# A spectral convolution block: four of sixteen group-sum pieces moved to ScalarE, and another order for the opening of its inverse part

### What does this kernel compute?

```python
# x: 8 samples x 128 channels x 64 latitudes x 128 longitudes, float32
def reference(x, ...):
    return x + block(group_norm(x, G=32))       # groups of 4 channels, over all pixels

def block(x):
    y = ln_channels(x, ln1_g, ln1_b)
    xf = sht(y)                                 # rfft over longitude, Legendre sums over latitude
    yf = einsum('bihw,oihw->bohw', xf[:, :, :32, :32], w_spec_r + 1j * w_spec_i)
    y = isht(pad(yf))                           # inverse Legendre, then irfft
    y = gelu(y + conv1x1(x, skip_w, skip_b))
    z = ln_channels(y, ln2_g, ln2_b)
    z = conv1x1(gelu(conv1x1(z, fc1_w, fc1_b)), fc2_w, fc2_b)
    return gelu(y + z)
```

### What was edited?

Forward part: the statistics of columns 2048 to 4095 of each sample are taken by ACT, as sums of the values and of their squares (four passes over 1024 columns, behind the copies of steps 1 to 4). DVE keeps 12 of 16 pieces, two a step, and joins both with two more small instructions. The averaging matrix takes twice its value.

Opening of the inverse part: the first sample's rows of the last four chunks go from tile to tile (`straight_rows`); chunks 12 to 14 are kept in a tile that has come free, and all samples' rows of the four chunks are stored to DRAM later (`s_rest`), from ACT's queue. The inverse matmuls of chunks 12 to 14 stand ahead of the last piece of the last product, and the spectrum of chunks 0 to 14 is parked and its first quarter turned without waiting for chunk 15, whose rows are stored and turned by themselves from ACT's queue. The skip products of the first two steps stand ahead of the wait for `z_t`, in banks of their own. The inverse matmuls of the second sample begin at step 2, not at step 1. One piece of the fourth weight slot is loaded earlier, and the pieces of the last weights are cut at other places.

```diff
-STATS = (3, 2, 3, 3, 3, 2)
+STATS = ((0, 1), (2, 3), (8, 9), (10, 11), (12, 13), (14, 15))
+SHARED = (4 * 512, 8 * 512)
...
+LAST_PIECES = ((0, 8), (8, 20), (20, 28), (28, TERMS))
...
+        def last_chunk_rows():
+
+            per = LAT // 2 // TURNS
+            return (z_t[CHUNKS - 1:128:CHUNKS, 0:per * C].rearrange("p (n o) -> p n o", o=C),
+                    scratch[0].rearrange("(n a j o) -> a n j o", a=8, j=CHUNKS, o=C)[:, 0:per, CHUNKS - 1, :])
+
         def product_rows(b, r, j0, j1):
 
             return yt[64 * r:64 * r + TERMS, j0:j1, :], spec_y[b + B * r, j0:j1, :, :].rearrange("j t o -> t j o")
 
+        def product_tile(j):
+
+            return kept[:, j - (CHUNKS - SLOTS), :] if CHUNKS - SLOTS <= j < CHUNKS - 1 else ys[j % 2]
+
         def chunk_rows(j, q):
 
             t0, t1 = QUARTERS[q]
-            return spec_y[:, j, t0:t1, :].rearrange("p t o -> p (t o)"), ys[j % 2][32 * q:32 * q + 16, 0:(t1 - t0) * C]
+            return spec_y[:, j, t0:t1, :].rearrange("p t o -> p (t o)"), product_tile(j)[32 * q:32 * q + 16, 0:(t1 - t0) * C]
+
+        def straight_rows(j, q, r):
+
+            t0, t1 = QUARTERS[q]
+            return (yt[64 * r + t0:64 * r + t1, j, :],
+                    product_tile(j)[32 * q + B * r:32 * q + B * r + 1, 0:(t1 - t0) * C])
+
+        def kept_rows(q):
+
+            t0, t1 = QUARTERS[q]
+            return (spec_y[:, CHUNKS - SLOTS:CHUNKS - 1, t0:t1, :].rearrange("p j t o -> p j (t o)"),
+                    kept[32 * q:32 * q + 16, :, 0:(t1 - t0) * C])
...
+            sp.wait_ge(s_leg, 2 * B - 3)
+            load_piece(3, 3, 0)
...
-            for e in range(2):
-                sp.wait_ge(s_yo[e], 64 * (CHUNKS // 2 - e))
-            for r in range(2):
-                dst, src = product_rows(0, r, CHUNKS - SLOTS, CHUNKS - 1)
-                sp.dma_start(dst, src).then_inc(s_yt1, 16)
+            park_chunks(CHUNKS - SLOTS, CHUNKS - 1, s_zd3, 1, s_zo)
+            sp.wait_ge(s_zo, 32 * SLICES)
+            turn_spectrum(0, 0)
             sp.wait_ge(s_ya, CHUNKS)
             sp.wait_ge(s_yd, CHUNKS)
-            for q in (2, 3):
-                dst, src = chunk_rows(CHUNKS - 1, q)
-                sp.dma_start(dst, src).then_inc(s_yo[1], 16)
-            park_chunks(CHUNKS - SLOTS, CHUNKS - 1, s_zd3, 1, s_zo3)
-            sp.wait_ge(s_yo[1], 64 * CHUNKS // 2)
-            dst, src = product_rows(0, 0, CHUNKS - 1, CHUNKS)
-            sp.dma_start(dst, src).then_inc(s_yt, 16)
+            for q in range(4):
+                dst, src = straight_rows(CHUNKS - 1, q, 0)
+                sp.dma_start(dst, src).then_inc(s_straight[1], 16)
+            sp.wait_ge(s_zo3, 16)
+            turn_spectrum(1, 0)
             load_pixels(0, 1)
-            park_chunks(CHUNKS - 1, CHUNKS, s_zd, SLICES, s_zo)
-            sp.wait_ge(s_zo3, 32)
-            sp.wait_ge(s_zo, 32 * SLICES)
-            for k in range(TURNS):
-                turn_spectrum(k, 0)
-                if k == 0:
-                    load_products(1)
+            turn_spectrum(2, 0)
+            sp.wait_ge(s_rest, 128)
+            load_products(1)
             load_pixels(0, 2)
+            turn_spectrum(3, 0)
             load_pixels(0, 3)
-            for i in range(SLICES):
+            sp.wait_ge(s_zn, 16)
+            for i in range(SLICES - 1):
                 park_slice(1, i, 1)
...
-                    if last and blk in (0, 2, 4, 6):
-                        pe.wait_ge(s_wp[blk // 2], 16)
+                    for k, (t0, _) in enumerate(LAST_PIECES):
+                        if last and 4 * blk == t0:
+                            if k == len(LAST_PIECES) - 1:
+                                pe.wait_ge(s_zd, SLICES - 1)
+                                pe.wait_ge(s_straight[0], 128 * (SLOTS - 1))
+                                inverse_chunks(CHUNKS - SLOTS, CHUNKS - 1, 6).then_inc(s_il3, 1)
+                            pe.wait_ge(s_wp[k], 16)
...
+                    if b == 1 and i == 0:
+                        pe.wait_ge(s_g1, 2)
                 if i == 0 and not first:
-                    pe.wait_ge(s_yt, b * 32 + 32)
+                    pe.wait_ge(s_yt, b * 32)
...
+                at = 6 if first and i == 1 else 0
                 if first and i == 0:
                     pe.wait_ge(s_zd, 2)
-                else:
+                elif first and i == 2:
+                    pe.wait_ge(s_g1, 1)
+                elif not (first and i == 1):
                     pe.wait_ge(s_g1, b * STEPS + i)
                 lats = xb[:, i * STEP:(i + 1) * STEP].rearrange("p (k e l) -> p e k l", e=2, l=LON)
-                for e in range(2):
-                    nc.tensor.matmul(banks(e, 1), skip_s[:, :], lats[:, e, :, :], start=True, stop=False)
+                if not (first and i == 1):
+                    for e in range(2):
+                        nc.tensor.matmul(banks(e, 1), skip_s[:, :], lats[:, e, :, :], start=True, stop=False)
                 if first and i == 0:
-                    stay_warm(2, 5)
+                    lats = xb[:, STEP:2 * STEP].rearrange("p (k e l) -> p e k l", e=2, l=LON)
+                    pe.wait_ge(s_zd3, 1)
+                    for e in range(2):
+                        nc.tensor.matmul(banks(6 + e, 1), skip_s[:, :], lats[:, e, :, :], start=True, stop=False)
+                    stay_warm(2, 1)
                 if i % 2 == 0:
                     pe.wait_ge(s_zx[i // 2], 16 * b + 16)
+                    if first and i == 0:
+                        pe.wait_ge(s_zn, 16)
                 for k in range(TILES // 2):
                     n = i * (TILES // 2) + k
                     for e in range(2):
                         rows = slice(COMP * e, COMP * e + COMP)
-                        ins = nc.tensor.matmul(banks(e, 1)[:, k * LON:(k + 1) * LON],
+                        ins = nc.tensor.matmul(banks(at + e, 1)[:, k * LON:(k + 1) * LON],
                                                z_t[rows, n * 128:(n + 1) * 128], c_idft[rows, :],
...
-                    if not last and first <= i < SLICES + first:
-                        inverse_slice(b + 1, i - first, False)
+                    if not last and 2 * first <= i < SLICES + 2 * first:
+                        inverse_slice(b + 1, i - 2 * first, False)
...
-            pe.wait_ge(s_zd, SLICES - 1)
-            pe.wait_ge(s_yt1, 32)
-            inverse_chunks(CHUNKS - SLOTS, CHUNKS - 1, 6).then_inc(s_il3, 1)
-            stay_warm(2, 5)
+            stay_warm(2, 3)
             pe.wait_ge(s_ya, CHUNKS)
             pe.wait_ge(s_yd, CHUNKS)
-            pe.wait_ge(s_yt, 32)
+            pe.wait_ge(s_straight[1], 128)
             inverse_chunks(CHUNKS - 1, CHUNKS, 4).then_inc(s_il, 1)
             sample(0, True, False)
             for b in range(1, B - 1):
...
+            def shared_sums(x, h, xl, k):
+
+                if k == 0:
+                    act.wait_ge(s_xl[h][1], xl)
+                if 4 * x + k:
+                    act.wait_ge(s_gsum, 4 * x + k)
+                at = SHARED[0] + k // 2 * (SHARED[1] - SHARED[0]) // 2
+                nc.scalar.activation(unread, xa[h][:, at:at + (SHARED[1] - SHARED[0]) // 2],
+                                     ACT.Square if k % 2 else ACT.Copy, scale=1.0 / (2 * PIX) ** (0.5 if k % 2 else 1),
+                                     accum_out=gn_sum[h][:, k:k + 1]).then_inc(s_gsum, 1)
...
+                    if 1 <= r < 5 and on(1, True):
+                        shared_sums(s + 1, 1 - h, 16 * (p + h) + 16, r - 1)
...
-                store_chunk(j, range(2 if j == CHUNKS - 1 else 4))
+                if j < CHUNKS - SLOTS:
+                    store_chunk(j)
+                else:
+                    act.wait_ge(s_ya, j + 1)
+                    act.wait_ge(s_yd, j + 1)
+                    for q in range(4):
+                        for r in range(j == CHUNKS - 1, 2):
+                            dst, src = straight_rows(j, q, r)
+                            nc.scalar.dma_start(dst, src).then_inc(s_straight[j == CHUNKS - 1], 16)
                 if j == CHUNKS // 2 + 1:
                     load_products(0, 0, CHUNKS // 2, s_yt0)
-                if j == CHUNKS - SLOTS:
+                if j == CHUNKS - SLOTS - 1:
                     for e in range(2):
                         act.wait_ge(s_yo[e], 64 * (CHUNKS - SLOTS) // 2)
                     load_products(0, CHUNKS // 2, CHUNKS - SLOTS, s_yt2)
-            act.wait_ge(s_yo[1], 64 * CHUNKS // 2)
-            dst, src = product_rows(0, 1, CHUNKS - 1, CHUNKS)
-            nc.scalar.dma_start(dst, src).then_inc(s_yt, 16)
+            act.wait_ge(s_zx[0], 16)
+            act.wait_ge(s_zd, SLICES)
+            nc.scalar.dma_start(scratch[0].rearrange("(p r j o) -> p r j o", p=128, r=2, o=C)[:, :, CHUNKS - 1, :],
+                                z_lat.rearrange("p (r j) o -> p r j o", r=2)[:, :, CHUNKS - 1, :]).then_inc(s_zo3, 16)
+            act.wait_ge(s_zo3, 16)
+            dst, src = last_chunk_rows()
```

(95 more changed lines are left out.)

### Where does the old version spend its time?

How to read it: one execution, slowest core, us unless ns; L and a number is a source line. 1 busy time by engine, 2 the same in 40 slices (tenths; PEclk the granted TensorE clock), 3 DMA queues, 4 the chain that set the end, 5 groups by cost and what they waited for, 6 DMA issues and landing times.

```text
span 884.5 us, 19981 instructions
## 1 busy us (share of the span) xinstructions
PE 774.6 (88%) x7794; PEld 535.7 (61%) x7794; DVE 549.7 (62%) x1752; ACT 390.4 (44%) x586; POOL 428.7 (48%) x422
## 2 busy tenths in 40 slices
PE   0788999999998966667699999999999999999995
PEld 0577778887885845556355555655556565565552
DVE  5997898888502322222137777767777676777666
ACT  0454555545620100000026556565655655665664
POOL 0786778777810000000015556555655655655765
PEclk9977999989956988888699999999999999999999
DMA  9798998989799999999695587686776777675542
GB/s 347 274 326 295 315 296 281 297 291 312 251 323 418 378 417 420 408 416 406 222 262 176 195 293 233 225 286 214 261 252 227 239 265 244 230 267 198 202 168 119
DMA packets 126735, 248.76 MB, mean 281 GB/s; under 512 B 8370, under 2 KB 83762, under 8 KB 114610
## 3 DMA queue, kind: packets, MB, share of 16 engines
q1 hardware_dynamic: 122946, 242.48, 77.5%
q10 hardware_dynamic: 3696, 5.01, 1.6%
HBM read 176.03 MB, written 71.43 MB: 280 GB/s over the span
## 4 chain that ended last, share of the span: by engine, by line
PE 25%; POOL 25%; issue 17%; DVE 15%; DMA 15%; ACT 2%; SPq 0%; ACTq 0%; POOLq 0%; DVEq 0%
POOL arena L554 14%; DMA arena<-in_w_spec 11%; POOL l_r L546 10%; DVE ln_st L1133 6%; DVE gn_st L1086 6%; PE ps L619 5%; PE ps L603 4%; PE ps L699 3%; PE ps L585 3%; PE ps L796 2%; PE ps L805 1%; DMA arena<-in_x 1%; PE ps L667 1%; PE ps L831 1%; PE ps L854 1%
## 5 line engine op out<-in xcount | busy, mean ns | idle before, releaser
L546 POOL TENSOR_TENSOR l_r<-l_w,minus_half 128x8 f32<-128x8 f32 x64 | 105.4, 1647 | 373.8 <-DVE l_w L1125 373.8
L554 POOL TENSOR_TENSOR arena<-arena 128x1024 f32<-128x1024 f32 x63 | 149.5, 2373 | 3.2 <-ACT arena L1030 3.1
L1008 ACT ACTIVATE arena<-ps,gn_cur 128x1024 f32<-128x1024 f32 x64 | 71.3, 1115 | 145.6 <-PE ps L805 145.6
L1238 DVE TENSOR_TENSOR arena<-ps,arena 128x1024 f32<-128x1024 f32 x64 | 78.4, 1225 | 90.0 <-PE ps L854 89.7
L796 PE MATMUL ps<-arena,skip_s 128*128 128x512 f32 x256 | 121.2, 596 | 5.0 <-issue 3.8
L1133 DVE BATCH_NORM_STATS2 ln_st<-ps 128x6 f32<-128x128 f32 x512 | 108.0, 282 | 26.1 <-PE ps L585 26.1
L699 PE MATMUL ps<-arena,extra 128*16 128x128 f32 x2048 | 83.0, 322 | 39.4 <-DMA arena<-in_w_spec 36.0
L1253 DVE BATCH_NORM_STATS2 l_st<-ps 128x6 f32<-128x128 f32 x512 | 107.1, 283 | 0.0
L913 ACT ACTIVATE extra<-ps 128x512 f32<-128x512 f32 x128 | 76.3, 596 | 69.5 <-DVE ln_st L1133 68.8
L699 PEld LDWEIGHTS ps<-arena,extra 128*16 128x16 f32 x2048 | 69.2, 114 | 53.2 <-DMA arena<-in_w_spec 38.9
L585 PE MATMUL ps<-c_ident,arena 128*128 128x128 f32 x512 | 79.6, 306 | 22.4 <-POOL arena L493 22.0
(11 more groups left out here) (80 smaller groups left out, 1089.2 us busy)
## 6 DMA issues: line engine op xcount, KB each, us to landing
arena<-in_x SPq DMA_DIRECT2D x63, 1024.0 KB, 6.2
arena<-in_w_spec SPq DMA_DIRECT2D x11, 4224.0 KB
out_dram<-arena SPq DMA_DIRECT2D x63, 512.0 KB, 3.4
arena<-spec_x SPq DMA_DIRECT2D x32, 512.0 KB, 7.1
spec_x<-arena SPq DMA_DIRECT2D x126, 128.0 KB, 3.4
spec_x<-arena SPq DMA_DIRECT2D x62, 256.0 KB, 2.7
arena<-in_w_spec SPq DMA_DIRECT2D x15, 1024.0 KB, 22.0
arena<-spec_x SPq DMA_DIRECT2D x8, 1024.0 KB
```

What stands on the lines that cost most here:

```text
L546: nc.gpsimd.tensor_tensor(l2_r[i % 2][:, :], l2_w[i % 2][:, 3, :], minus_half[:, :], ALU.pow)\
L554: nc.gpsimd.tensor_tensor(ob[i % 2], r2[i % 2], xb[:, k * STEP:(k + 1) * STEP], ALU.add)\
L1238: nc.vector.tensor_tensor(rr[i % 2], banks(6 if last and n < B * STEPS - 1 else 2, 2), g[i % 4], ALU.add).then_inc(s_r, 1)
```

### How long did it take before?

| | before |
|---|---|
| time, median of 3 runs | 883.28 us (879.62 to 886.74) |
| profiled execution: time, span | 886.34 us, 884.5 us |
| PE busy (share of the span) | 774.6 us (88%) |
| DVE busy | 549.7 us (62%) |
| ACT busy | 390.4 us (44%) |
| POOL busy | 428.7 us (48%) |
| DMA, mean | 281 GB/s, 248.76 MB |
| mean granted TensorE clock | 0.923 |

### What happened to the run time?

Slower: a run takes 0.74% more time than it did.

The changed kernel takes 892.2 us (median of 9 runs, 885.47 to 901.53), against 883.28 us before: 1.0074 times as long, 95% interval 1.0046 to 1.0101. Its profiled execution took 892.2 us, with a span of 890.4 us. Medians here are of all executions, and ratios are of the means of the fast ones, without any that took over 1.5% more than the fastest of its kernel (901.53 us here).

What follows compares the result with a forecast made beforehand. The prediction took a DVE-PE chain of waits to bound the forward part, the weight stream the products, and PE the steady inverse part. Sum: 883.3 - 10 (forward) - 11 (opening) - 1 (weights), 861 us, range 850 to 873.

Steps and rivals of the forecast that it cites:

- DVE's group sums stand on the chain, so less of them is a gain: Forward part: 11 of 16 group-sum pieces on the chain, 8 after; 1.8 us less per sample, 10 us in all.
- ACT has room for four more passes: Forward part: ACT, busy 14.42 of 26 us, can take four more passes of about 1.1 us each.
- this danger for ACT's copies: Forward part: ACT's copies may wait behind the added passes; in the slower case 2 us a sample, +14 us.
- The opening is 11 us shorter up to the first inverse transform: Opening, 20.4 us from last product to first inverse transform: one transfer replaces two, only chunk 15 goes twice; about 11 us less.
- The second trip: Opening: the spectrum's way through DRAM, 7.3 us before; only chunk 15 still makes it, estimated at 5 us.
- The second sample's rows arrive later, but its matmuls start one step later, which absorbs that: Opening, second sample: later rows cost nothing because its matmuls start one step later; no size of its own given.
- The weights loaded earlier give 1 us: Products part, bound by the weight stream: 1 us less in the sum for weights loaded earlier.
- The strongest way to the other side: Forward part and opening: ACT's passes delay copies (+14 us), late stores stall PE for the opening's whole gain; 892 us, slower 0.03.
- The row on the forward part: Forward part: transfers busy 0.92 of the time, PE 24.39 of 26 us, so at most about 2 us off a sample's 28.

### Why was the prediction wrong?

The prediction was 861 us, by 10 us less in the forward part, 11 in the opening of the inverse part and 1 for weights loaded earlier. It was wrong in direction: measured were 892.2 us, 0.74% more than before by the ratio of means. The main cause of that is the opening: rebuilt alone, with the group sums as before, it makes the kernel 0.71% slower (interval 0.45% to 0.97%), while the group sums alone change nothing that can be measured (0.9981, interval 0.9952 to 1.0010). In the rebuilt opening PE stands still for 10.3 us in the third step, until the second sample's rows have landed.

Its steps, put in short:

- "DVE's group sums stand on the chain, so less of them is a gain." That held: with four of sixteen pieces left out and nothing in their place the kernel took 871.21 us, 1.61% less.
- "ACT has room for four more passes." This step failed. By busy share there was room (14.42 of 26 us busy), but the gain of 10 us didn't come. With the same passes two by two behind the copies of steps 2 and 4, and not one by one behind those of steps 1 to 4, the kernel took 875.32 us, 0.9895 of before. So the place of the passes, more than the passes, ate the gain. How the place acts is argued from the trace: the square root for the channel statistics stands behind passes in ACT's queue, and POOL's tables, which come from it by way of DVE's reciprocal, waited 24.8 us in the forward part in place of 14.5, and 18.6 with the passes moved. The passes' place ahead of ACT's other instructions, its copies among them, changed too, and neither was tried by itself. The prediction named this danger for ACT's copies and set it aside.
- "The opening is 11 us shorter up to the first inverse transform." It was 4.3 us. The way of the last chunk's product to its inverse matmuls took 7.5 us after the change (426.07 to 433.56), 13.1 before and by the estimate 4.5: four short transfers took 2.75 us to issue on ACT's queue and four more 2.91 on SP's, which began only at 428.58, and the last landed at 433.42. The second trip, chunk 15 by DRAM into `z_t`, was put at 5 us and took no less than before, from 433.56 to 441.99, 8.4 us in place of 7.3. And the product's end came no earlier, although its weights did, because its last piece stood behind matmuls that waited for transfers of chunk 14.
- "The second sample's rows arrive later, but its matmuls start one step later, which absorbs that." This step failed, and it turned a gain into the loss. These matmuls started at 459.11 in place of 451.73, 33.0 us after the last product's end in place of 25.8, and PE stood still for 10.3 us before them; after that its granted clock was 0.50 for 4 us, 1.00 before the change. The late stores, about 1.1 MB from ACT's queue, the pixels and the turned quarters take the transfers in just that stretch. The wait for the stores is the last link, but not the cause by itself: with rows that wait for no store (values of other chunks), the matmuls still started 31.6 us after the product's end. Without the stores, and so without the wait, they start after 24.6 us, and the opening alone takes 1.0022 of before in place of 1.0071; with the second sample's load moved ahead of pixels and turned quarters, again with values of other chunks, it takes 1.0025. So the runs put the cause in that stretch of transfers, in the work moved into it and in its order. How much of it is either stays open.
- "The weights loaded earlier give 1 us." The product of chunk 14 had its weights at 407.88 us in place of 409.83, 2 us sooner, and the wait of the last product for chunk 14's rows took it back.
- The strongest way to the other side, as the prediction put it, was that ACT's passes and the late stores both take back what was won, for 892 us. Its two terms don't give that number: 861 with 14 and 11 added is 886. That the time came out at 892 is chance: ACT's passes cost what DVE's relief had brought and no more, and the opening lost more than it had won. The row on the forward part was read a hundredth too low as well (transfers 0.92 of the time, where it says 0.93), which changes nothing.

The profile shows the stores in the way. Transfers by queue in the changed kernel, 444 to 452 us (q10 is ACT's, q1 SP's; packets, MB, share of 16 engines):

```profile
q10 hardware_dynamic: 327, 0.87, 59.6%
q1 hardware_dynamic: 1061, 0.57, 23.0%
```

The stores hold 59.6% of the engines' time in these 8 us, and all of SP's loads get 23.0%. The Trainium skill says (DMA: Bandwidth & Descriptors, Issuing engines are not separate DMA queues) that transfers from several engines run on the same 16 DMA engines and interleave. This trace agrees: the packets of both queues share the engines' time in these 8 us, 82.6% of it together, so stores moved to another engine's queue don't leave SP's loads alone.

### What carries over to other kernels?

Before work goes to an engine with room by its busy share, look at what stands behind it in that engine's queue: four passes of 1.06 us a sample brought nothing that could be measured in one place, where an instruction of 0.3 us that others wait for stood behind them, and 1.05% in another. When stores are taken off the chain, look where they land: put off to the start of the next part, they met the loads that this part's first steps need. A gain of 4.3 us at the first step is worth nothing if a wait two steps on ends 7.4 us later.

### What did the runs show of the hardware?

DVE's addition of two pairs of sums, two elements a partition, took 0.1 us in the first sample but about 0.9 in each later one. The timeline of the changed kernel (start us, us, engine):

```profile
17.76 0.10 DVE L1182 TENSOR_TENSOR gn_add<-gn_sum 128x2 f32<-128x2 f32 x1
```

```profile
67.08 1.20 POOL L527 TENSOR_SCALAR arena<-arena,gn_tab 128x1024 f32<-128x1024 f32 x1
...
67.42 0.86 DVE L1182 TENSOR_TENSOR gn_add<-gn_sum 128x2 f32<-128x2 f32 x1
```

It ends at 67.42 + 0.86 = 68.28 us, and so does POOL's normalisation (67.08 + 1.20). In all seven later samples it ends within 0.02 us of such an instruction; in the first sample POOL isn't at work. The Trainium skill says (SBUF — State Buffer, SBUF: two separate sides) that of a DVE instruction with two SBUF inputs and a GpSimd instruction that reads SBUF the one that starts first has a shared pair of ports for the whole instruction, and the other is blocked. This trace agrees, with 0.8 us more for an addition of two elements. The wait isn't new, though: in the kernel before, the DVE instruction that stands there (`gn_mv`, L1096) took 0.63 us in the median and 0.22 at the least, and after the change the same instruction, now behind the addition, takes 0.21. With the passes moved, in one of seven samples the addition took 0.10 us, begun 0.21 us behind POOL's start, and it was the next DVE instruction that took 0.89. The moved passes have this addition too, so it isn't what sets the two placements apart; what it costs by itself wasn't tried.

ACT's sum along a row comes with a second instruction, which reads the accumulator, 194 ns in the median, behind each pass of 1057 ns (the changed kernel's instructions of that line: ns min/median/max):

```profile
L996 ACT ACTIVATE arena<-arena x32: 1047/1057/1071, 9.8 to 209.9; 128x1024 f32<-128x1024 f32 x32
L996 ACT ACTIVATION_READ_ACCUMULATOR arena<-arena x32: 186/194/213, 10.7 to 210.8; 128x1 f32 x32
```
